# Windowed attention: output product with channels on the partitions, softmax sums from a block of ones, reciprocal by logarithm and exponential on ScalarE

### What does this kernel compute?

```python
q, k, v = (qkv[..., 0, :], qkv[..., 1, :], qkv[..., 2, :])
q = _l2norm(q) * jnp.exp(scale)
k = _l2norm(k)
attn = jnp.einsum('bnhqd,bnhkd->bnhqk', q, k)
...
attn = attn + bias + jnp.asarray(_SHIFT_MASK)
attn = jax.nn.softmax(attn, axis=-1)
out = jnp.einsum('bnhqk,bnhkd->bnhqd', attn, v)
...
return jnp.einsum('bhwc,cd->bhwd', out, w_proj) + b_proj
```

### What does the change do?

The output product swaps its operands: `vbd` is now the weights (32 channels of a group, no ones) and `pT` moves, so the result has channels on the partitions and queries along the free dimension, in a bank of its own, `p_O`. A second set of four products has `heads2`, a block of ones, as the weights; it gives each softmax sum on the 16 partitions of its head, in `p_den`, which shares the bank of the norms with `p_xT`. ScalarE computes the reciprocal as exp(-ln(sum)), and VectorE multiplies `p_O` by it straight into `oT`. VectorE's reciprocal, the transpose of the output and ScalarE's copy of it are gone. On ScalarE the norms' logarithm and exponential move ahead of the copies of q, k and v; on VectorE the multiplication moves behind `qkn`. `oT` has seven buffers, not two.

```diff
-        vbd = [sb(f"vbd{i}", [P, 2, GRP, VW]) for i in range(PPS)]
+        vbd = [sb(f"vbd{i}", [P, 2, GRP, 2 * HD]) for i in range(PPS)]
...
-        rc = [sb(f"rc{i}", [P, HEADS]) for i in range(2)]
-        on = [sb(f"on{i}", [P, C]) for i in range(2)]
-        oT = [sb(f"oT{i}", [P, P]) for i in range(2)]
+        ld = [sb(f"ld{i}", [P, P]) for i in range(2)]
+        rc = [sb(f"rc{i}", [P, P]) for i in range(2)]
+        oT = [sb(f"oT{i}", [P, P]) for i in range(PPS)]
+        heads2 = sb("heads2", [P, 2, HD])
...
         p_n = ps("p_n", [P, 512])
+        p_den, p_xT = p_n[:, 256:384], p_n[:, 384:512]
         p_qkv = ps("p_qkv", [P, 4, P])
-        p_tr = ps("p_tr", [P, 512])
-        p_xT, p_oT = p_tr[:, 0:P], p_tr[:, 192:320]
-        p_O = p_tr[:, 320:320 + GRP * VW].rearrange("p (g v) -> p g v", g=GRP)
+        p_O = ps("p_O", [P, P])
...
 # TensorE
                         p.wait("sq", 2)
                         p.wait("rs", 1, 2, 1)
+                        p.wait("den", -2, 2, 1)
+                        p.wait("xT", 3)
                         nc.tensor.matmul(p_n[:, 0:256], same_head[:, :], sq[p.slot(2)][:, :], start=True, stop=True).then_inc(S["norm"], 1)
...
-                        p.wait("xT", 3)
-                        p.wait("oT", -3)
-                        p.wait("on", -2, 2)
-                        for w in range(2):
-                            for g in range(GRP):
-                                mm = nc.tensor.matmul(p_O[64 * w:64 * w + 64, g, :], pT[r][:, g, 64 * w:64 * w + 64],
-                                                      vb[:, w, g, :], start=True, stop=True)
+                        p.wait("oT", -2)
+                        p.wait("rs", 2, 2, 1)
+                        for g in range(GRP):
+                            rows = slice(32 * g, 32 * g + 32)
+                            for w in range(2):
+                                nc.tensor.matmul(p_O[rows, 64 * w:64 * w + 64], vb[:, w, g, :], pT[r][:, g, 64 * w:64 * w + 64], start=True, stop=True)
+                        for g in range(GRP):
+                            mm = nc.tensor.matmul(p_den[32 * g:32 * g + 32, :], heads2[:, :, :].rearrange("p e c -> p (e c)"), pT[r][:, g, :], start=True, stop=True)
                         mm.then_inc(S["outp"], 1)
...
-                    if p.has(-2):
-                        p.wait("on", -2, 2)
-                        p.wait("on", -1, 2)
-                        p.wait("xT", 3)
-                        p.wait("oT", -3)
-                        nc.tensor.transpose(p_oT, on[p.slot(-2)][:, :], ident[:, :]).then_inc(S["oTp"], 1)
                     if p.has(4):
                         r = p.slot(4)
                         p.wait("xh", 4)
-                        p.wait("on", -1, 2)
                         p.wait("xT", 3)
-                        p.wait("oT", -3)
+                        p.wait("rs", 2, 2, 1)
+                        p.wait("den", -1, 2, 1)
                         nc.tensor.transpose(p_xT, xh[r][:, :], ident[:, :]).then_inc(S["xTp"], 1)
...
 # ScalarE (the block of the norms, Ln and Exp into nl and rs, stands ahead of the copies of q, k, v now)
+                    if p.has(-1):
+                        r = p.slot(-1)
+                        p.wait("outp", -1)
+                        nc.scalar.activation(ld[r][:, :], p_den, ACT.Ln).then_inc(S["den"], 1)
+                        p.wait("den", -1, 2, 1)
+                        p.wait("oT", -3)
+                        nc.scalar.activation(rc[r][:, :], ld[r][:, :], ACT.Exp, scale=-1.0).then_inc(S["den"], 1)
                     if p.has(0):
                         p.wait("logit", 0, 3)
                         p.wait("pTp", -2)
                         nc.scalar.activation(pr[p.slot(0)][:, :], lm[p.slot(0)][:, :, :].rearrange("p h k -> p (h k)"), ACT.Exp).then_inc(S["prob"], 1)
-                    if p.has(-2):
-                        p.wait("oTp", -2)
-                        p.wait("xTp", 4)
-                        p.wait("proj", -4)
-                        nc.scalar.activation(oT[p.slot(-2)][:, :], p_oT, ACT.Copy).then_inc(S["oT"], 1)
...
 # VectorE
-                    if p.has(-1):
-
-                        r = p.slot(-1)
-                        p.wait("outp", -1)
-                        p.wait("oTp", -3)
-                        nc.vector.reciprocal(rc[r][:, :].rearrange("p (g e) -> p g e", g=GRP), p_O[:, :, 32:34]).then_inc(S["on"], 1)
-                        p.wait("on", -1, 2, 1)
-                        rr = rc[r][:, :].rearrange("p (g e o) -> p g e o", g=GRP, o=1).to_broadcast([P, GRP, 2, HD])
-                        nc.vector.tensor_tensor(on[r][:, :].rearrange("p (g e c) -> p g e c", g=GRP, e=2),
-                                                p_O[:, :, 0:32].rearrange("p g (e c) -> p g e c", e=2), rr, ALU.mult).then_inc(S["on"], 1)
...
                         nc.vector.scalar_tensor_tensor(qkn[r][:, :], rs[r][:, :], QK_EPS ** -0.5, qk[r][:, :], ALU.min, ALU.mult).then_inc(S["qkn"], 1)
+                    if p.has(-1):
+                        r = p.slot(-1)
+                        p.wait("outp", -1)
+                        p.wait("den", -1, 2)
+                        p.wait("proj", -1 - PPS)
+                        nc.vector.tensor_tensor(oT[(p.u - 1) % PPS][:, :], p_O[:, :], rc[r][:, :], ALU.mult).then_inc(S["oT"], 1)
```

More of the change, by code:

```diff
@@ L397, in attention @@
             "xh", "xTp", "xT", "qkvp", "qk", "v", "sq", "norm", "rs", "qkn", "kn", "scores",
-            "logit", "prob", "pTp", "pT", "outp", "on", "oTp", "oT", "proj", "x1", "dot", "wstat", "wrstd", "score", "passed", "passed_sp")}
+            "logit", "prob", "pTp", "pT", "outp", "den", "oT", "proj", "x1", "dot", "wstat", "wrstd", "score", "passed", "passed_sp")}
         N = PAIRS
@@ L518, in emit @@
                         p.wait("x1", -4)
-                        nc.tensor.matmul(p_proj, oT[p.slot(-3)][:, :], wproj[:, :], start=True, stop=True).then_inc(S["proj"], 1)
-                    if p.has(-2):
-                        p.wait("on", -2, 2)
-                        p.wait("on", -1, 2)
-                        p.wait("xT", 3)
-                        p.wait("oT", -3)
-                        nc.tensor.transpose(p_oT, on[p.slot(-2)][:, :], ident[:, :]).then_inc(S["oTp"], 1)
+                        nc.tensor.matmul(p_proj, oT[(p.u - 3) % PPS][:, :], wproj[:, :], start=True, stop=True).then_inc(S["proj"], 1)
                     if p.has(4):
@@ L582, in emit @@
                         xrstd(0, 0)
+                    if p.has(2):
+                        r = p.slot(2)
+                        p.wait("norm", 2)
+                        nc.scalar.activation(nl[r][:, :], p_n[:, 0:256], ACT.Ln, bias=eps[:, 2:3]).then_inc(S["rs"], 1)
+                        p.wait("rs", 2, 2, 1)
+                        p.wait("qkn", 0)
+                        nc.scalar.activation(rs[r][:, :], nl[r][:, :], ACT.Exp, scale=-0.5).then_inc(S["rs"], 1)
                     if p.has(3):
@@ L647, in _ @@
                     nc.vector.memset(vbd[i][:, :, :, :], 0.0)
+                nc.vector.memset(heads2[:, :, :], 0.0)
                 nc.vector.memset(vb_cols[:, :], 0.0).then_inc(S["setup"], 1)
                 v.wait_ge(S["setup"], 1)
-                for i in range(PPS):
-                    nc.vector.memset(vbd[i][0:64, :, :, 32:33], 1.0)
-                    nc.vector.memset(vbd[i][64:128, :, :, 33:34], 1.0)
+                for e in range(2):
+                    nc.vector.memset(heads2[64 * e:64 * e + 64, e, :], 1.0)
                 v.wait_ge(S["consts_in"], 16 * 8)
```

### Where does the old version spend its time?

The page is one execution under the profiler, slowest core; times in us unless marked ns, Lnnn a source line. Parts: engine busy times, 40 slices in busy tenths (PEclk is TensorE's granted clock), DMA queues, the critical chain, the costliest instruction groups (busy, mean ns, idle before and its releaser), DMA issues. The chain is left out here.

```text
span 11025.2 us, 125122 instructions
## 1 busy us (share of the span) xinstructions
PE 4769.1 (43%) x29069; PEld 2965.3 (27%) x29069; DVE 5592.9 (51%) x14901; ACT 3867.4 (35%) x9265; POOL 6152.7 (56%) x6259
## 2 busy tenths in 40 slices
PE   0111777777775998784232232232222323323000
PEld 0111666666663554552011011011111101101000
DVE  9997988888886776552121121211211212112477
ACT  0011777777772555332121121121111212212255
POOL 0000444444441221676777777777777777777675
PEclk9755999998996999887666666666666666666555
DMA  0000111111112222553222222222222222222366
GB/s 21 0 0 36 36 32 35 35 32 35 32 35 78 62 61 59 142 147 74 44 47 49 40 51 45 41 51 43 45 48 45 47 44 45 50 40 48 137 237 240
DMA packets 1325844, 659.79 MB, mean 60 GB/s; under 512 B 1058255, under 2 KB 1239100, under 8 KB 1320764
## 3 DMA queue, kind: packets, MB, share of 16 engines
q1 hardware_dynamic: 1142396, 576.49, 19.2%
q0 software_dynamic: 183104, 80.22, 6.2%
HBM read 344.86 MB, written 313.71 MB: 60 GB/s over the span
## 5 line engine op out<-in xcount | busy, mean ns | idle before, releaser
L1843 POOL DMA_INDIRECT gr_rec<-rec,gr_idx x4096 | 3963.3, 968 | 1248.8 <-issue 1247.9
L1864 PE MATMUL gr_p_h<-gr_tT,gr_w 128*128 128x512 f32 x1568 | 848.0, 695 | 3682.3 <-ACT gr_hT L1898 3648.9
L1983 DVE TENSOR_SCALAR gr_pen<-gr_same 128x64 f32<-128x64 f32 x64 | 13.7, 215 | 3170.5 <-DMA gr_rec<-rec,gr_idx 3170.5
L1864 PEld LDWEIGHTS gr_p_h<-gr_tT,gr_w 128*128 128x128 f32 x1568 | 347.0, 226 | 4164.8 <-ACT gr_hT L1898 3734.0
L549 POOL TENSOR_TENSOR at_sq<-at_qk 128x256 f32<-128x256 f32 x392 | 263.9, 673 | 2121.3 <-ACT at_qk L591 2118.9
L1911 ACT ACTIVATE gr_ee<-gr_dd 128x512 f32<-128x512 f32 x64 | 40.3, 629 | 3598.4 <-DVE gr_dd L2002 3598.4
L1869 PE MATMUL gr_p_y<-gr_hT,gr_w 128*128 128x512 f32 x1568 | 688.9, 592 | 0.0
L1963 DVE STREAM_TRANSPOSE gr_z<-gr_yb 128x2048 f32<-128x2048 f32 x98 | 226.5, 2311 | 895.4 <-ACT gr_yb L1903 863.9
L1898 ACT ACTIVATE gr_hT<-gr_p_h,gr_b 128x512 f32<-128x512 f32 x784 | 517.8, 688 | 190.2 <-PE gr_p_h L1864 186.9
L2151 POOL DMA_INDIRECT cb_a<-scan,cb_idx x392 | 503.9, 1286 | 133.7 <-issue 121.1
L1347 POOL DMA_INDIRECT adst<-co_rec,co_idx x448 | 422.8, 944 | 202.5 <-issue 148.5
(11 more groups left out here) (364 smaller groups left out, 13262.2 us busy)
## 6 DMA issues: line engine op xcount, KB each, us to landing
y<-gr_z SPq DMA_DIRECT2D x392, 256.0 KB, 5.2
cb_y<-y SPq DMA_DIRECT2D x28, 3584.0 KB
gr_rec<-rec,gr_idx POOLq DMA_INDIRECT x4096, 2.4
scan<-gr_out SPq DMA_DIRECT2D x64, 768.0 KB, 3.5
at_xs<-in_x_win SPq DMA_DIRECT2D x56, 448.0 KB, 3.9
x<-at_x SPq DMA_DIRECT2D x56, 448.0 KB, 4.5
ff_x<-x SPq DMA_DIRECT2D x56, 448.0 KB, 3.3
x<-ff_x SPq DMA_DIRECT2D x784, 32.0 KB
```

Of the source, the lines that this page charges most:

```text
L1843: nc.gpsimd.indirect_dma_start(out=rec[s][:, j, :], out_offset=None, in_=rec_dram, in_offset=bass.IndirectOffsetOnAxis(ap=idx[s][:, j:j + ...
L1864: nc.tensor.matmul(p_h[m % 4][:, :], w1[:, P * m:P * (m + 1)], tT[b.k][:, :], start=True, stop=True).then_inc(S["hp"], 1)
```

### How fast was the old version?

| what | us |
|---|---|
| median of 3 runs (lowest to highest) | 11039.16 (11031.26 to 11051.44) |
| profiled execution, its own time | 11027.03 |
| its span | 11025.2 |
| busy over the span: PE, DVE, ACT, POOL | 4769.1, 5592.9, 3867.4, 6152.7 |

### What happened to the run time?

The edit hardly moved the run time (-0.25%).

The changed kernel takes 11017.78 us (median of 12 runs, 10996.96 to 11032.01) against 11046.7 us (11019.68 to 11053.94) on the same chips: ratio 0.9975, 95% interval 0.9967 to 0.9982, 29 us by the medians, 0.25% faster. The profiled execution has a span of 10998.9 us against 11025.2. Of these 26 us, 25 lie in the attention loop: from the first addition of the bias (`at_lg`) to the last, 2296.0 us before and 2271.0 us after.

The account below looks back on a forecast made before the run. VectorE was taken as nearest to a limit (busy 1964 of 2220 us), with ScalarE bounding light steps. 56 strips x (5 x 0.24 - 0.4) gave 45 us saved: 10,995 us, 0.4% faster, range 10,930 to 11,085.

Parts of the forecast that it names:

- The reciprocal, 0.24 us in five of seven steps: Attention loop, VectorE: dropping the reciprocal saves 0.24 us in each heavy step, five of seven in the sum over 56 strips.
- the light steps going from 4.5 to 4.9 us: Attention steps without much extra VectorE work, bounded by ScalarE: its added logarithm and exponential cost 0.4 us per strip.
- The 4.51 us: Attention loop, a light step: ScalarE's time between query copies, almost without pause, read as ScalarE bounding such steps.
- TensorE's products, 1.4 us for the 24 passes: Attention output and sums on TensorE: 24 passes at 59 ns, little more than the old product and transpose together.
- The way to a slower kernel (11,090 us): Attention loop: bands don't overlap, logarithm delays softmax exponential, light steps 5.4 us, 0.9 us lost a strip; slower overall 0.26.
- its wait of 280 us: Attention loop, TensorE: the output transpose's wait for VectorE goes; mostly slack, so given nothing.

### Why was the prediction right, and which terms were not?

The forecast was a saving of 0.4% (from 11,039 to 10,995 us), and the measured one is 0.25%, 29 us. The main cause is shown: VectorE no longer runs a reciprocal and then waits for it. Put back with its wait into the changed loop at its fastest, it made nine of the loop's fourteen steps longer, the lightest among them, and the loop 57 us longer. Two things make up the result. The changed loop would be 67 us shorter (2229.1 us with ten covered waits a step left out and the loop shifted in TensorE's program, 2296.0 before), and 42 of these are given back, because where TensorE's loop lies now its code is brought anew at every turn (2271.0 us as changed). That the forecast's total came this near is in part luck: it took off 22 us for ScalarE, which the runs don't bear out, and had nothing for the 42 us of the code, and both make the saving smaller.

- **The reciprocal, 0.24 us in five of seven steps, 67 us in the forecast's sum (92 if every step paid).** Right mechanism, a little too large. Put back with its wait into that fastest loop it cost 57 us, in nine steps of fourteen, and without the wait 10. The price wasn't its busy time of 0.2 us, which is the same in both, but that its successor waits for its result: 0.23 us from start to start against 0.12. Of the five steps that didn't grow, one absorbs it where VectorE waits for TensorE (its idle time there fell from 1.28 to 0.90 us); the others were not taken apart.
- **ScalarE, the light steps going from 4.5 to 4.9 us, 22 us off the saving.** Wrong. ScalarE got 121 us busier in the 2220 us of the loop that were compared, but the steps with the least extra work got shorter (4.02 to 3.77 us, 4.85 to 4.65), and with the added exponential left out the thirteen steps behind the turn lost 13 us at most, the lightest 0.01 us of its 3.77. The 4.51 us in which the forecast saw ScalarE go nearly without a pause lay right behind an interval of 7.78 us from one such copy to the next, and one step of VectorE took only 4.02 us; that fits ScalarE catching up there and not setting the pace. In the changed kernel VectorE idles for half a microsecond or more in only four of fourteen steps.
- **TensorE's products, 1.4 us for the 24 passes.** Too large. The 16 passes of the product and the 8 that make the sums took 0.68 us together, 0.71 on average over the loop:

```profile
3001.07 0.46 PE L502 MATMUL at_p_O<-at_pT,at_vbd 128*32 128x64 f32 x16 [0.30 <-ACT at_nl L583]
3001.32 0.43 PE L504 MATMUL at_p_n<-at_pT,at_heads 128*32 128x128 f32 x8
```

  From the start of the first to the end of the last (3001.75) are 28 ns a pass, less than half of the 59 ns of the old passes, though these have 64 and 128 columns and the old ones 34. That pace fits bands of 32 output rows that run side by side. The Trainium skill (TensorEngine Tiling, Tiling Modes) says that separate tiles load and multiply in parallel; the rows agree.
- **The way to a slower kernel (11,090 us): products one after another, and the logarithm waiting for them.** It didn't come. The 24 passes took less time than the old 16 (0.71 us against 0.94 on average), and ScalarE waited 3.5 us in all for the sums.
- **What the forecast had no term for: the code of the loop.** With 24 passes in place of 16, each with its load of weights, TensorE's loop is 1770 instructions long, not 1589. At each turn TensorE then stood for 3.4 to 3.7 us, ScalarE waited for its norm product, VectorE for ScalarE, and the first step grew from 5.88 to 7.52 us. It is shown from two sides. The changed loop with ten covered waits a step left out took 11,017 us, and the same loop behind 58 idle instructions that run once took 10,971, with 15 packets of code in place of 240. The old loop behind 176 such instructions took 46 us more than without them, with 98 packets in place of 11.

Open: why the old loop, shifted, stalls at some turns only; and 10 us between the old loop and the new one with the reciprocal and its wait put back (2296.0 against 2285.7), which were not taken apart. All that the change does beside the reciprocal comes to these 10 us: TensorE's transpose of the output and its wait of 280 us, which the forecast gave nothing, ScalarE's added work, and a stop of ScalarE at the turn that of these two only the old loop has.

### What carries over to other kernels?

Price a short instruction on the pacing engine by the time from its start to that of the next one, and ask who waits for its result: with a successor that waits it cost over five times as much here as without (57 us, 10 us). Count the instructions that a change adds to a loop's body, on every engine; when a step at the turn of the loop gets longer while most others get shorter, look at the instruction queues and at idle time that ends in "issue" before blaming the work. If that is it, shifting the loop by a few idle instructions ahead of it can be worth more than the change itself: 46 us here, in a loop with ten covered waits a step left out, against 29. Leaving out the waits alone brought nothing that could be measured, and shifting the longer loop, with its waits, wasn't tried.

### What did the runs show of the hardware?

- On TensorE 58 instructions that run once, ahead of a loop of 1699 instructions, took the packets of the instruction queue q8 in the loop from 240 to 15 (that it is TensorE's follows from these runs, which changed only TensorE's program), and the time from 11,016.9 to 10,971.4 us. The Trainium skill (Runtime: NRT & Kernel Launch, Instruction fetch mechanics) gives TensorE 2048 instructions, eight blocks of 256. An unshifted loop of 1589 instructions that isn't brought anew fits that; nine packets an iteration for one of 1770, which is under 2048 too, isn't told there. The same section says in a note that this memory is only two cache lines; for TensorE the 11 packets before don't fit that.
- VectorE stands for some 3.1 to 3.4 us on average at each turn in every version, over 80 us in all; nothing here tried to take that away.
- ScalarE stood for 40.6 us in all at the turns before and for none after, with its loop's code changed. The queue q14 went with it: 262 packets in the loop before, 137 after, and 263 with 41.8 us of ScalarE's stop where the exponential was left out. Before, VectorE's own stop at the turn covered most of it (in the step behind the turn VectorE waits 0.18 us for ScalarE on average); where the exponential was left out the first step was 0.93 us longer with the stop than without.
- A reciprocal of 128x8 values on VectorE, busy for 0.2 us, let the next instruction start after 0.12 us where nothing waits for it, and after 0.23 us where the next one waits for its semaphore (means over the loop).
